# Attention and gated FFN on one core: q and k rotated by channel rows and stacked per head through HBM

## The edit

q and k are computed with channels on the partitions: the weight columns are reordered so that QK 0 to 3 are q even, q odd, k even and k odd channels, each 128x512, and ScalarE adds the bias while it evicts. Six operations of 128x512 rotate each of q and k (RP), ScalarE rounds the high part (HI), VectorE takes the low part (LO). SyncE writes high and low parts to HBM (WS, 12 transfers a batch) and reads them back stacked per head (RD, 16 a batch): 48 rows per head in `q_st` and `k_st`, which now hold all eight pairs. The maxima of four heads are turned by one small transpose (MT), negated by ScalarE, and put by 8 DMAs (MD) into four more rows of `q_st`, against fixed selector rows in `k_st`; they are no longer split. T1q, T1k, T2, MX and the second copy of q are gone. A and B take two banks and alternate between the two heads of a pair. GpSimd masks two heads with one instruction, V handles two tiles at once, and all lists are new and written out for all eight batches, with the banks named.

```diff
-WORK = {"A": ("dve", "a_taken"), "B": ("act", "exp_done"), "T2": ("act", "q_st2_ready"),
-        "T1q": ("act", "q_st_ready"), "T1k": ("act", "k_st_ready"),
+WORK = {"A": ("dve", 2), "B": ("act", 2), "MT": ("act", 1), "XT": ("act", 1), "QK": ("act", 1), "V": ("dve", 1),
...
     "pe": """
+        ... WT10.0@4 FLAG0.0 G0.0@5 U0.0@6 G1.0@0 U1.0@1 G2.0@2 U2.0@3 G3.0@4 G4.0@5 U3.0@6 G5.0@0 U4.0@1 U5.0@2 XT0.1@3
+        XT1.1@4 QK0.1@6 A0.0@51 A1.0@03 A2.0@24 QK1.1@6 A3.0@51 QK2.1@0 A4.0@63 A5.0@24 DN0.0@5 A6.0@16 A7.0@32 MT0.0@4 QK3.1@1 A8.0@45
...
+                elif kind == "WS":
+                    t, e = divmod(i, 2)
+                    need(sp, lo_ready, 4 * b + i + 1)
...
+                    parts = (1, 0, 0) if t else (0, 1, 0)
+                    for s, low in enumerate(parts):
+                        sp.dma_start(scratch[b % 2][t][:, e, s], high_low[:, e, low, :].bitcast(F32)).then_inc(part_written[e], 16)
+                elif kind == "RD":
...
+                    for dst, src in ((q_st, scratch[b % 2][0]), (k_st, scratch[b % 2][1])):
+                        by_row = src.rearrange("(n a) e s j c -> a (e s j) n c", a=2)
+                        for a in range(2):
+                            sp.dma_start(dst[64 * a:64 * a + STACK, 2 * i:2 * i + 2, :].bitcast(F32),
+                                         by_row[a, :, 2 * i:2 * i + 2, :]).then_inc(stacked[i], 16)
+                elif kind == "MD":
+                    need(sp, max_ready, GROUPS * b + i + 1)
+                    for tt in range(TT):
+                        for a in range(2):
+                            sp.dma_start(q_st[64 * a + STACK:64 * a + STACK + 4, 2 * i:2 * i + 2, tt * P:(tt + 1) * P].bitcast(F32),
+                                         minus_max[32 * tt:32 * tt + 4, i % 2:i % 2 + 1, :].bitcast(F32).broadcast_to([4, 2, P]))\
+                                .then_inc(max_placed[i % 2], 16)
...
+            def scores(kind, b, i, parts, weights, moving, rows):
+
+                pair, d = divmod(i, 3)
+                dst = [take_bank(kind, b, i, 0), take_bank(kind, b, i, 1)]
+                n = len(parts[2 * d])
+                for k in range(n):
+                    for j in range(2):
+                        h, tile, col = parts[2 * d + j][k]
+                        lhs, rhs, w = weights(pair, h, tile, rows), *moving(pair, h, tile, rows)
+                        last = pe.matmul(dst[j][:, col:col + w], lhs, rhs, start=True, stop=True)
...
-                elif kind in ("T1q", "T1k"):
...
-                elif kind == "T2":
...
+                elif kind == "QK":
+                    t, e = divmod(i, 2)
...
+                    nc.scalar.activation(qk_raw[:, e, :], w_of(kind, b, i)[:, :], ACT.Identity, bias=bias_qk[:, i:i + 1],
+                                         scale=1.0).then_inc(raw_ready, 1)
+                elif kind == "HI":
...
+                    nc.scalar.copy(high_low[:, e, 0, :], rot[:, e, :]).then_inc(hi_ready, 1)
+                elif kind == "MT":
...
+                    nc.scalar.activation(minus_max[:, i % 2, :], w_of(kind, b, i)[:, 0:P], ACT.Identity, scale=-1.0).then_inc(max_ready, 1)
...
-                elif kind == "LOq":
...
-                elif kind == "MX":
...
+                elif kind == "LO":
...
+                    nc.vector.tensor_tensor(high_low[:, e, 1, :], rot[:, e, :], high_low[:, e, 0, :].bitcast(F32), ALU.subtract)\
+                        .then_inc(lo_ready, 1)
```

More of the change, by code:

```diff
@@ L18 @@
 HEADS, HD = 16, 16
+HALF = HD // 2
 HID = 768
@@ L24 @@
 GROUPS = HEADS // 4
-ST = 4 * HD
+PARTS = 3
+STACK = PARTS * HD
 VW = HD + 1
@@ L166, in token_of @@
[L166 to L176, removed]
-    if b < 0:
-        return [(kind, ahead, index) for kind, ahead, index in map(token_of, START[engine].split())]
-    return [item for item in steps(engine, b) if 0 <= item[1] < BATCH]
+        WQ0.0 RS0.0 WC0.0 RP6.0 RP7.0 RP8.0 SQ0.0 RP9.0 RP10.0 RP11.0 RS0.1 NM0.1 NM1.1 NM2.1 NM3.1 RP0.1 RP1.1 RP2.1 RP3.1 RP4.1 RP5.1
@@ new lines, with plan @@
+        B0.6 RP8.7 B1.6 RP9.7 B2.6 RP10.7 RP11.7 B3.6 B4.6 B5.6 B6.6 B7.6 B8.6 B9.6 B10.6 B11.6 B12.6 B13.6 B14.6 B15.6 B16.6 B17.6
+        AD0.5 AD1.5 B18.6 B19.6 B20.6 B21.6 B22.6 B23.6 B0.7 B1.7 B2.7 B3.7 B4.7 B5.7 B6.7 B7.7 B8.7 B9.7 AD0.6 B10.7 B11.7 B12.7 AD1.6
+        B13.7 B14.7 B15.7 B16.7 B17.7 B18.7 B19.7 B20.7 B21.7 B22.7 B23.7
+    """,
+}
+def plan(engine):
+    for text in ORDER[engine].split():
+        item, _, banks = text.partition("@")
+        name, _, batch = item.partition(".")
+        kind = name.rstrip("0123456789")
+        yield kind, int(batch), int(name[len(kind):]), [int(x) for x in banks]
@@ L183 @@
 class Bank:
     def __init__(self):
-        self.of, full, kinds, seen, at = {}, {"act": 0, "dve": 0}, {}, {}, 0
-        for b in range(-1, BATCH + 1):
-            for item in plan("pe", b):
-                if item[0] in WORK:
-                    kind, first = item[0], WORK[item[0]][0]
-                    full[first] += 1
-                    kinds[kind] = kinds.get(kind, 0) + 1
-                    self.of[item] = (at, full[first], seen.get(at))
-                    seen[at] = (kind, kinds[kind])
-                    at = (at + 1) % WORK_BANKS
@@ L200, in build @@
-def build(nc, x, wq, bq, wk, bk, wv, bv, wo, bo, w_gate, w_up, w_down, consts, out):
+        self.of, full, kinds, seen = {}, {"act": 0, "dve": 0}, {}, {}
+        for kind, b, i, banks in plan("pe"):
+            if kind not in WORK:
+                continue
+            first = WORK[kind][0]
+            assert len(banks) == WORK[kind][1]
+            for j, at in enumerate(banks):
+                full[first] += 1
+                kinds[kind] = kinds.get(kind, 0) + 1
+                self.of[kind, b, i, j] = (at, full[first], seen.get(at))
+                seen[at] = (kind, kinds[kind])
@@ L250, in build @@
         h_lo = sb("h_lo", [P, HT, SEQ], F32R)
-        gate = sb("gate", [P, 2, TT // 2, 2 * DM], F32)
+        gate = sb("gate", [P, 2, 2, SEQ], F32)
         res = sb("res", [P, TT, DM], F32)
@@ L254, in build @@
         flag_i = sb("flag_i", [P, 1], I32)
-        w3_raw = rot[:, 0, :, :].rearrange("p t c -> p (t c)")[:, 0:KT * 3 * DM].rearrange("p (k c) -> p k c", k=KT)
-        wo_raw = rot[:, 1, :, :].rearrange("p t c -> p (t c)")[:, 0:KT * DM].rearrange("p (k c) -> p k c", k=KT)
+        gate_flat = gate[:].rearrange("p a b c -> p (a b c)")
+        w3_raw = gate_flat[:, 0:KT * 3 * DM].rearrange("p (k c) -> p k c", k=KT)
+        wo_raw = gate_flat[:, KT * 3 * DM:KT * 4 * DM].rearrange("p (k c) -> p k c", k=KT)
         w_nat = probs[:, 0:9, :].rearrange("p (w a) c -> p w (a c)", w=3)
+        start_t = attn[:, 0:2, :].rearrange("p t d -> p (t d)")
+        scratch = [[nc.dram_tensor(f"parts_{which}{n}", (HEADS, 2, PARTS, HALF, SEQ), F32, kind="Internal").ap()
+                    for which in "qk"] for n in range(2)]
         ps_o = ctx.enter_context(nc.psum_tensor("ps_o", [P, SEQ], F32))
@@ L291, in need, with wait_full, w_of @@
                 eng.wait_ge(s, value)
-        def run(name, eng, do):
-            for b in range(-1, BATCH + 1):
-                for item in plan(name, b):
-                    do(item)
-        def wait_full(eng, name, item):
-            need(eng, full[name], bank.of[item][1])
-        def w_of(item):
-            return ps_w[bank.of[item][0]]
+        def wait_full(eng, kind, b, i, j=0):
+            need(eng, full[WORK[kind][0]], bank.of[kind, b, i, j][1])
+        def w_of(kind, b, i, j=0):
+            return ps_w[bank.of[kind, b, i, j][0]]
         def wt_cols(i):
@@ L315, in tanh_at, with rope_at, h_lo_at, low_part @@
             return b * (HT + 2) + j + 1
-        def rot_of(b, pair, which):
-            c = which * DM + pair * 2 * HD
-            return rot[:, b % 2, :, c:c + 2 * HD].rearrange("p t (h c) -> p t h c", h=2)
-        def add_x(eng, tensor_tensor, item):
-            kind, b, i = item
+        def rope_at(b, t, n):
+            if (b, t) == (0, 0):
+                return start_rope_done, n
+            return rope_done, 6 * (2 * b + t - 1) + n
+        def h_lo_at(b, i):
+            mine = [j for j in range(HT) if (j in POOL_LOWS) == (i in POOL_LOWS)]
+            return h_lo_ready["pool" if i in POOL_LOWS else "dve"], b * len(mine) + mine.index(i) + 1
+        def low_part(name, eng, tensor_tensor, b, i):
+            if (name == "pool") == (i in POOL_LOWS):
+                need(eng, h_hi_ready, b * HT + i + 1)
+                tensor_tensor(h_lo[:, i, :], hid[:, i % 2, :], h_hi[:, i, :].bitcast(F32), ALU.subtract).then_inc(h_lo_ready[name], 1)
+        def add_x(eng, tensor_tensor, b, i):
             need(eng, prod_ready, 2 * b + i + 1)
@@ L328, in add_x, with normalise @@
             r = res[:, 2 * i:2 * i + 2, :].rearrange("p t d -> p (t d)")
[L329 to L333 removed]
+            tensor_tensor(r, r, gate[:, b % 2, i, :], ALU.add).then_inc(res_ready, 1)
```

(122 more changed lines are left out.)

684 lines of the change are left out of this document (330 added, 354 removed).

## The program it belongs to

```python
xn = _layernorm(x)
q, k, v = (xn @ w + b for each)            # (8, 512, 16, 16)
q, k = _apply_rope(q), _apply_rope(k)      # pairs (2j, 2j+1) rotated by position
scores = einsum('bhqd,bhkd->bhqk', q, k) / sqrt(16) + causal
s = (softmax(scores) @ v) @ wo + bo
g = silu((silu(xn @ w_gate.T) * (xn @ w_up.T)) @ w_down.T)   # int weights / 127
result = x + s * g
```

## The kernel as it stood

| | |
|---|---|
| Time, median of 3 runs | 655.64 us (645.84 to 661.17) |
| Span of the profiled execution | 648.3 us |
| TensorE matmuls | 584.9 us busy (90%), 4452 instructions |
| TensorE weight loads | 435.2 us (67%) |
| VectorE | 553.3 us (85%), 1735 instructions |
| ScalarE | 401.4 us (62%) |
| GpSimd | 359.0 us (55%) |
| VectorE, mask and maxima of A (L732) | 239.5 us, and 71.8 us to read the accumulator |
| TensorE, products of A (L502) and B (L513) | 119.4 and 112.5 us, 512 of each |
| VectorE, bias of q and k (L697) | 22.0 us, 32 of 688 ns |
| VectorE, one low part of 128x512 (L777) | 750 ns |
| ScalarE, evictions of T1q, T1k and T2 (L610) | 75.1 + 38.4 us, 192 of 0.6 us |
| SyncE, one DMA issue | 0.37 to 0.68 us for up to 512 KB; 1.3 us for 768 KB; one of 5.38 us behind them |
| Chain that ended last | PE 68%, DVE 20%, issue 5%, ACT 3% |
| DMA | 17.80 MB, mean 27 GB/s |

### Its profile

How to read it: one execution, slowest core, us unless ns; L and a number is a source line. 1 busy time by engine, 2 the same in 40 slices (tenths; PEclk the granted TensorE clock), 3 DMA queues, 4 the chain that set the end, 5 groups by cost and what they waited for, 6 DMA issues and landing times.

```text
span 648.3 us, 13260 instructions
## 1 busy us (share of the span) xinstructions
PE 584.9 (90%) x4452; PEld 435.2 (67%) x4452; DVE 553.3 (85%) x1735; ACT 401.4 (62%) x897; POOL 359.0 (55%) x697
## 2 busy tenths in 40 slices
PE   1729999999989998999989998999989998999984
PEld 0616776678757775778757786678757786677743
DVE  2748999897899979997899979998899988998943
ACT  2413647885568555885568655875568755876771
POOL 1260578555865288465874388464874388522530
PEclk9957998999979998999979999999979999999978
DMA  8300100000030000300020000300021000200020
GB/s 231 133 1 1 34 2 1 1 2 2 2 99 1 2 1 2 98 3 2 1 86 13 2 1 2 99 1 2 1 65 36 2 2 1 66 2 1 2 66 33
DMA packets 16389, 17.80 MB, mean 27 GB/s; under 512 B 576, under 2 KB 15936, under 8 KB 16320
## 3 DMA queue, kind: packets, MB, share of 16 engines
q1 hardware_dynamic: 15232, 15.86, 7.7%
q10 hardware_dynamic: 1088, 1.05, 0.5%
HBM read 12.71 MB, written 4.19 MB: 26 GB/s over the span
## 4 chain that ended last, share of the span: by engine, by line
PE 68%; DVE 20%; issue 5%; ACT 3%; POOL 2%; DMA 2%; ACTq 0%; DVEq 0%; POOLq 0%
PE ps_w L435 30%; PE ps_o L528 10%; PE ps_w L513 8%; PE ps_w L484 7%; PE ps_w L502 7%; DVE ps_w L732 6%; PE ps_w L490 2%; PE ps_w L537 2%; DMA rot<-L_attn_wo 2%; DVE q_nat L739 2%; DVE k_nat L722 2%; DVE hid L759 1%; PE ps_w L449 1%; DVE hid L762 1%; DVE row_max L732 1%
## 5 line engine op out<-in xcount | busy, mean ns | idle before, releaser
L732 DVE CUSTOM_DVE_ANT_0 ps_w<-ps_w,cst 128x512 f32<-128x512 f32 (+3 forms) x512 | 239.5, 514 | 21.0 <-PE ps_w L502 20.4
L620 ACT ACTIVATE probs<-ps_w 128x512 f32<-128x512 f32 (+1 forms) x384 | 188.0, 538 | 52.1 <-PE ps_w L513 42.9
L823 POOL TENSOR_SCALAR_AFFINE_SELECT probs<-probs 128x128 f32<-128x128 f32 (+1 forms) x384 | 132.7, 357 | 119.1 <-ACT probs L620 118.1
L513 PE MATMUL ps_w<-q_st,k_st 64*128 64x512 f32 (+3 forms) x512 | 112.5, 370 | 16.1 <-DVE vals L702 9.0
L502 PE MATMUL ps_w<-k_st,q_st 48*128 48x256 f32 (+3 forms) x512 | 119.4, 370 | 6.1 <-DVE wgu_lo L708 5.9
L513 PEld LDWEIGHTS ps_w<-q_st,k_st 64*128 64x128 f32 x512 | 68.7, 195 | 51.8 <-issue 20.0
L528 PE MATMUL ps_o<-probs,vals 128*32 128x512 f32 (+3 forms) x1024 | 93.0, 479 | 1.8 <-POOL probs L823 1.8
L610 ACT CAST q_st<-ps_w 128x512 fp32r<-128x512 f32 x128 | 75.1, 598 | 20.8 <-PE ps_w L484 18.7
L355 POOL TENSOR_TENSOR rot<-qk_raw,cst 128x512 f32<-128x512 f32 x30 | 40.1, 1337 | 85.9 <-DVE qk_raw L697 85.9
L502 PEld LDWEIGHTS ps_w<-k_st,q_st 48*128 48x128 f32 x512 | 67.4, 195 | 22.6 <-issue 11.3
L435 PE MATMUL ps_w<-xt_hi,wgu_hi 128*128 128x512 f32 x192 | 80.2, 418 | 0.2
(11 more groups left out here) (91 smaller groups left out, 1194.0 us busy)
## 6 DMA issues: line engine op xcount, KB each, us to landing
xn<-L_attn_x SPq DMA_DIRECT2D x8, 512.0 KB, 5.0
res<-L_attn_x SPq DMA_DIRECT2D x8, 512.0 KB, 3.9
result<-res SPq DMA_DIRECT2D x8, 512.0 KB, 2.9
probs<-L_ffn_w_gate SPq DMA_DIRECT2D x1, 768.0 KB, 12.5
probs<-L_ffn_w_up SPq DMA_DIRECT2D x1, 768.0 KB, 14.1
probs<-L_ffn_w_down SPq DMA_DIRECT2D x1, 768.0 KB, 14.9
cst<-shape_constants SPq DMA_DIRECT2D x1, 384.0 KB, 5.6
rot<-L_attn_wq ACTq DMA_DIRECT2D x1, 256.0 KB, 4.7
```

What stands on the lines that cost most here:

```text
L513: last = pe.matmul(dst[:, col:col + w], k_st[rows, pair % 4, kt * P:(kt + 1) * P], q_st2[rows, pair % 2, kt * P:SEQ], start=True, stop=True)
L620: nc.scalar.activation(probs[:, (pair % 2) * SLOTS + slot, col:col + WIDTH[c]], w_of(item)[:, 0:WIDTH[c]], ACT.Exp, scale=QSCALE).then_inc ...
L732: last = nc.vector.tensor_tensor_reduce(out=w_of(item)[:, col:col + w], in0=w_of(item)[:, col:col + w], in1=cst[:, C_MASK + SEQ - w:C_MASK ...
L823: nc.gpsimd.affine_select(out=v, in_=v, compare_op=ALU.is_ge, fill=0.0, base=0, pattern=pattern, channel_multiplier=-1).then_inc(masked_do ...
```

## On the chip

The edit saved 10.1% of the run time.

The kernel after takes 582.64 us (median of 4 runs, 582.13 to 584.94); the kernel before took 658.2 us in its 4 runs. The runs of the kernel before spread from 645.84 to 661.17 us because some fell into a slower state of the chip, and the ratio, 0.8987 (95% interval 0.893 to 0.9044), compares the faster runs alone. The kernel is about 10% faster, where 17% was forecast.

The account below looks back on a forecast made before the run. The prediction took TensorE to bound the kernel mid-run, with VectorE next. After the change, both at 54 us gave 58 us a batch; 8 x 58 + 72 = 536 us of span, runs some 6 over: 542 us, 8 in 10 between 512 and 585.

Parts of the forecast that it names:

- TensorE's transposes: Three stacking transposes per pair on TensorE: removing them takes away 34.3 + 33.6 + 33.1 us, or 12.6 us a batch, leaving TensorE 58.
- Issuing the heads of a pair together: Score products on TensorE: strict alternation of the two row ranges saves 0 to 9 us a batch, 4 taken, so TensorE 54.
- The ends: Span outside the eight batches: 64 us before, 72 taken, as first scores follow batch 0's gate/up products and an HBM trip.
- above the span: Measured runs against the profile's span: runs were taken to be some 6 us over a span of 536 us.
- VectorE was forecast within 2 us: VectorE a batch: loses 15.4 us (low parts, maxima steps, bias addition), four low parts return at 0.75 us each, so 54.
- two engines that pass banks to each other: TensorE and VectorE, both at 54 us, pass seven banks two at a time; neither is full, so 58 us a batch.
- The way to the other side: In-order DMA queue, 63 transfers a batch: at 1.2 us each, a batch takes 76 us, kernel about 680; slower by over 2%: 0.03.

## Looking back

### Why the direction was right and the size was not

**The gain is TensorE's transposes.** The kernel before turned q, k and then q with its maxima on TensorE to stack them, 96 transposes a batch; the new one lets DMA do it. With 96 unread transposes a batch put back, the kernel took 656.99 us, where the kernel before took 650.79 us on the same chip, and each batch grew by 9.2 us, against 9.0 us between the two kernels. That TensorE was full, and that this was the change's main effect, was forecast rightly.

**They were priced by the wrong number.** The forecast took 12.6 us a batch from the busy time of their groups (34.3, 33.6 and 33.1 us over eight batches). A matmul counts as busy until its modelled end, after its successor has started; from start to start they cost 9.75 us a batch. This term was 2.9 us a batch too large. Four of these transposes are busy for 0.53 us, and the next product starts 0.36 us after them. The Trainium skill ("Perfetto Trace Analysis", "Identifying the Most-Contended Engine") says that matmul busy time is not a good measure of how close a kernel is to its roofline, because pipelined instructions look smaller in the trace. This trace agrees that it is a poor measure, but here the busy time is larger than what the work takes.

**Issuing the heads of a pair together won little, and nothing that reached the batch.** The forecast gave it 4 us a batch, between nothing and 9. Score products cost 18.8 us a batch from start to start before and 18.75 after. Part of that is waiting for what comes next, 1.36 us a batch before and 2.87 after. Without it they cost 17.45 and 15.9 us, so the new order may have won up to 1.6 us a batch, and waits of the same size stand in its place. No run undoes the pairing in full, so whether it did stays open. The overlap itself was there before: of 128 score products a batch, 40 started within 12 ns of the next one in the old kernel and 60 do in the new one, and with both heads forced into the same rows each score product's pitch rose by 52 ns in the old kernel and by 56 in the new one (at full clock). The step that failed was to take a third of the score products' time as open to overlap. That time was 29 us a batch by their busy time, where it is 18.8 from start to start, and the old timeline showed products of different rows starting 0.01 us apart.

**So TensorE went to 61.7 us a batch, not 54.** Before, it had 70.7 us besides its visible idle time. Take off 9.75, and add 0.55 for the transpose of the maxima; the rest (less waiting in P x v, more in the gate, up, q, k and v products) cancels to within 0.3 us. With 2.9 us of idle time the batch is 64.6 us, where the forecast said 58. Times eight that is 53 us too little. The ends were forecast at 72 us and cost 64, and the runs lie 2 us above the span, not 6: 542 + 53 - 8 - 4 = 583 us, as measured.

**VectorE was forecast within 2 us, but not what it does.** It fell from 66.5 to 56.1 us a batch (54 forecast; 0.9 us of the difference is that a low part takes a mean of 0.96 us and not 0.75). The forecast said that two engines that pass banks to each other would neither be full, and allowed 4 us; the visible idle time is 2.9. The runs show how stiff this is: 5.5 us more work a batch on VectorE cost 34 us in all (part of it perhaps through a lower clock, 0.922 granted for 0.952) though it had 8.5 us a batch to spare, it cost the same 34 us behind a slower TensorE, and 12.2 us less work gave back only 15 us. So with just over half of the work that the change took off VectorE put back into the new lists, the kernel took 616.46 us: TensorE alone does not set the batch. Yet the old lists carried 66.5 us of VectorE's work and the 96 transposes in 73.5 us a batch, where the new ones take 73.8 us with such transposes alone. What a load costs depends on the lists, then, and how much of the gain hangs on VectorE's lighter load, or was lost or won by the new lists, cannot be said. No run takes VectorE's work out of the old kernel, and none tests the 9 us a batch that ScalarE lost (48.6 to 39.3) or the 8 that GpSimd lost (46.2 to 38.4).

**The way to the other side did not happen.** One in-order queue with 63 transfers a batch could have been the new limit, at about 680 us, if each held it for 1.2 us. Each held it for 0.58 us, 36 us of a batch's 64.6. Without the trip for q and k the kernel took 582.38 us, the same. The maxima's small transfers, 32 a batch, were left in all runs; in the trace TensorE waits for them 7.5 us in all.

### What to carry to other kernels

Price work on TensorE from start to start in the timeline, not by the busy time of its groups, and look for products of different rows that already start together before giving overlap a price. Where engines hand banks to each other in fixed lists, test what added and removed work costs before trusting the average: here 38.6 us added on a VectorE with room cost 34 us, and 12.2 us a batch taken off it gave back 15 us. Layout work that DMA can do a batch ahead is worth moving off a full TensorE: here it cost nothing measurable, on a queue that was issuing for 36 of 64.6 us.

### What the runs showed of the hardware

Going from a product that fills the array to one that uses a part of its rows costs TensorE about 0.1 us. In the kernel after (start us, us, what):

```profile
302.42 0.39 PE L514 MATMUL ps_w<-xt_hi,wgu_hi 128*128 128x512 f32 x1
302.65 0.40 PE L514 MATMUL ps_w<-xt_lo,wgu_hi 128*128 128x512 f32 x1
302.98 0.62 PE L526 MATMUL ps_w<-q_st,k_st 52*128 52x256 f32 x4
```

The same product of 512 columns is followed after 0.23 us by one of its kind and after 0.33 us by a score product; over five batches the medians are 0.235 and 0.326 us. Both kernels pass 40 times a batch between score products and others, about 4 us if all cost that much, in either direction (an estimate from these two medians; the way back was not measured). The Trainium skill ("TensorEngine Tiling (Array Packing)", "Key Properties") says that changing the tiling mode drains TensorE. The longer pitch fits that; the trace does not show the drain itself.

Products of part of the rows are paid only in small part by their columns. A's matmuls stood 130 ns apart with a mean of 320 columns and 109 ns apart with 128, both with VectorE working on 128 columns. No run tests whether their weight loads, at 0.19 us each, are the reason.

An operation of VectorE can take twice as long while GpSimd works. Of the 32 low parts of 128x512 in the kernel after, the 9 that no operation of GpSimd overlaps take 0.68 us each. Of the 21 that GpSimd's operations cover by 95% or more, 19 take 0.78 to 1.68 us; the one that starts at 327.98 us takes 1.38. With GpSimd's rotation cut to a quarter of the columns, the mean of all 32 fell from 0.96 to 0.71 us.
